# A two-layer decoder on one core: query halves in the GLA levels, norms by tile, scores on two sets of banks, a new order at the routing

**Profiler page.** The page is one execution under the profiler, slowest core; times in us unless marked ns, Lnnn a source line. Parts: engine busy times, 40 slices in busy tenths (PEclk is TensorE's granted clock), DMA queues, the critical chain, the costliest instruction groups (busy, mean ns, idle before and its releaser), DMA issues.

```text
span 323.2 us, 5396 instructions
## 1 busy us (share of the span) xinstructions
PE 280.5 (87%) x2082; PEld 216.0 (67%) x2082; DVE 189.9 (59%) x509; ACT 138.7 (43%) x255; POOL 59.8 (18%) x74
## 2 busy tenths in 40 slices
PE   8899977689996988999799997778699876779995
PEld 3599864266664667988678886456465554479994
DVE  3358996575773465566634638765666647943332
ACT  2843103247766353362632463275567722144210
POOL 4028971049000000100000000100100013750000
PEclk9999999859999799999989999997799999999999
DMA  7760008000000000000000005700000000000002
GB/s 244 276 264 0 3 4 255 3 1 0 2 3 0 2 0 0 2 0 3 0 0 2 0 3 195 325 2 0 0 2 0 2 2 1 0 2 0 2 1 67
DMA packets 4090, 13.48 MB, mean 42 GB/s; under 512 B 241, under 2 KB 2320, under 8 KB 3680
## 3 DMA queue, kind: packets, MB, share of 16 engines
q1 hardware_dynamic: 2832, 10.66, 8.6%
q0 software_dynamic: 1232, 2.47, 2.7%
HBM read 12.60 MB, written 0.52 MB: 41 GB/s over the span
## 4 chain that ended last, share of the span: by engine, by line
PE 64%; DVE 19%; ACT 8%; issue 6%; DMA 2%; POOL 1%; SPq 0%; DVEq 0%; ACTq 0%; POOLq 0%
PE banks L999 55%; PE banks L1218 4%; DVE stats L617 2%; DVE rowmax L868 2%; DVE N L632 2%; PE banks L1016 2%; DVE disp L812 2%; DVE region_c L872 2%; DMA X<-in_x 2%; PE banks L1423 1%; DVE X L933 1%; ACT region_c L443 1%; DVE moments L621 1%; ACT nT L383 1%; DVE amax L826 1%
## 5 line engine op out<-in xcount | busy, mean ns | idle before, releaser
L999 PE MATMUL banks<-region_a 128*128 128x128 f32 (+2 forms) x316 | 43.0, 288 | 0.5 <-DVE region_a L984 0.5
L999 PEld LDWEIGHTS banks<-region_a 128*128 128x128 f32 x316 | 39.8, 195 | 3.6 <-DVE region_a L984 0.8
L545 ACT ACTIVATE region_a<-banks 128x512 f32<-128x512 f32 x32 | 19.0, 598 | 46.4 <-PE banks L999 46.4
L923 DVE TENSOR_TENSOR region_a<-banks,region_a 128x512 f32<-128x512 f32 x32 | 21.7, 686 | 26.4 <-ACT region_a L545 26.2
L999 PEld LDWEIGHTS banks<-region_b,region_a 128*128 128x128 f32 x256 | 31.8, 197 | 3.5 <-issue 2.4
L999 PE MATMUL banks<-region_b,region_a 128*128 128x128 f32 x256 | 32.4, 281 | 1.8 <-DVE X L933 1.8
L1218 PE MATMUL banks<-early_sb,region_c 128*103 128x128 f32 (+1 forms) x192 | 30.3, 295 | 3.6 <-ACT region_c L443 2.0
L868 DVE TENSOR_REDUCE rowmax<-banks 128x16 f32<-128x1232 f32 x16 | 23.0, 1438 | 17.3 <-PE banks L999 17.2
L1218 PEld LDWEIGHTS banks<-early_sb,region_c 128*103 128x103 f32 (+1 forms) x192 | 24.4, 166 | 11.0 <-issue 4.0
L999 PE MATMUL banks<-xhi,whi 128*128 128x512 f32 x64 | 28.1, 439 | 1.4 <-DVE region_a L923 1.3
L999 PE MATMUL banks<-xlo,whi 128*128 128x512 f32 x64 | 25.5, 398 | 0.0
(11 more groups left out here) (166 smaller groups left out, 467.9 us busy)
## 6 DMA issues: line engine op xcount, KB each, us to landing
region_e<-in_ffn SPq DMA_DIRECT2D x1, 4096.0 KB, 12.6
region_b<-in_ffn SPq DMA_DIRECT2D x1, 3072.0 KB, 10.0
whi<-in_ffn POOLq DMA_DIRECT2D x1, 2048.0 KB, 8.7
work_sb<-in_work SPq DMA_DIRECT2D x1, 1257.0 KB, 9.6
X<-in_x SPq DMA_DIRECT2D x2, 256.0 KB, 4.3
region_a<-in_glamask SPq DMA_DIRECT2D x1, 512.0 KB, 7.1
out<-X SPq DMA_DIRECT2D x2, 256.0 KB, 2.4
early_sb<-in_early SPq DMA_DIRECT2D x1, 448.5 KB, 4.0
```

The costliest lines, as they stand in the source:

```text
L545: act.activation(gact[:, u % 2, :], bank[2 * (u % 2)][:, :], ACT.Silu).then_inc(s.act, 1)
L923: dve.tensor_tensor(hid[:, i % 2, c, :], bank[2 * (u % 2) + 1][:, :], gact[:, u % 2, :], ALU.mult).then_inc(s.hid, 1)
L999: return pe.matmul(o, lhsT=l, rhs=r, start=start, stop=stop, **kw)
```

**Old kernel.**

| | us |
|---|---|
| runs | 325.52, 328.28, 325.76; median 325.76 |
| profiled execution | 324.97, its span 323.2 |
| busy | PE 280.5 (87%), PEld 216.0, DVE 189.9 (59%), ACT 138.7, POOL 59.8 |
| chain that ended last, by engine | PE 64%, DVE 19%, ACT 8%, issue 6%, DMA 2% |
| TensorE's waits for `N` (transposes of the norm, L1016) | 10.5 in 6 waits, the longest 3.0 |
| its waits for `region_c` from L872 (scores of the next tile) | 7.0 in 5 waits, the longest 3.0 |
| DVE L868 row maximum, L872 subtraction, each x16 | 1.438 and 1.441 mean |
| DVE L632 normalised tile, x48 | 0.341 mean |

**Reference program.**

```python
x = x + L0_attn(layernorm(x))    # gated linear attention (GLA): S = exp(g)*S + k v^T, o = q S, then gate, norm, W_out
x = x + L0_xattn(ctx, ctx, layernorm(x), mask)   # 16 heads, softmax over 77 keys
x = x + L0_ffn(layernorm(x))     # top 2 of 8 experts: silu(x W1) * (x W3) @ W2, weighted by the router
x = x + L1_attn(layernorm(x))    # causal, one softmax over the whole 512x512 matrix
x = x + L1_xattn(layernorm(x), ctx, ctx, mask)
x = x + L1_ffn(layernorm(x))     # top 2 of 8, capacity 80 slots per expert and sequence: dispatch, relu MLP, combine
```

**Patch.** Seven things change. (1) GLA levels 1 to 7 multiply and copy only the query columns that the level keeps (64 of 128). (2) Each tile of a norm signals by itself, and the transposes wait tile by tile. (3) In the first cross-attention the second tile's scores go to banks 4 to 7; the second sequence's norm moves ahead of the scores. (4) The last pair of each cross-attention uses score bank 3 in place of bank 6; `headsT` has two buffers; the third pair's projection and residual move behind the last weighted sums. (5) Layer 1's attention takes banks 5 and 6 in turn and a new order, in and behind the first mixture of experts. (6) The last norm of the second sequence is done in two halves of two tiles. (7) GpSimd's weighted rows wait for all dispatch rows; the transposes of them (`dpT`) move from iterations 0 to 4 to 2 to 7 of the last FFN, and the fills ahead of it shrink. The diff, cut to its core:

```diff
-DPT_AT = [[(n // NY, n % NY) for n in range(B * NY) if n // 2 == it] for it in range(NY)]
+DPT_AT = {2: (0, 1), 3: (2, 3), 4: (4,), 5: (5, 6), 6: (7, 8), 7: (9,)}
+COMB_AT = (YT_AT, [max(6, it) for it in YT_AT])
+def score_bank(g):
+    return NG if g == 1 else 0
+def pair_bank(p):
+    return 3 if p == NPAIR - 1 else 6
+def down_bank(i):
+    return 6 if i == len(UNITS) - 1 else 4
-A_BANK = ((5, 5, 5, 5, 5, 5, 5), (5, 6, 4, 5, 6, 4, 6))
+A_BANK = ((5, 6, 5, 6, 5, 6, 5), (5, 6, 4, 5, 6, 4, 6))
-FILL_ROUTING = (12, 8, 4, 6)
+FILL_ROUTING = (6, 4, 6)
...
 # GpSimd, the end
+            pool.wait_ge(s.disp, NT)
+            pool.wait_ge(s.b_prob, B)
+            pool.wait_ge(s.pv, 2 * NPAIR)
             for j in range(NT):
-                pool.wait_ge(s.disp, j + 1)
-                if j == 0:
-                    pool.wait_ge(s.pv, 2 * NPAIR)
                 pool.tensor_tensor(
                     wdisp[:, j, :, :], disp[:, j, :, :],
...
 # VectorE: a norm, a GLA level
-                for j in range(TPB):
-                    last = dve.tensor_scalar(N[:, b * TPB + j, :], ...)
-                last.then_inc(s.normed, 1)
+                t, n = rows(k, b)
+                for j in range(n):
+                    dve.tensor_scalar(N[:, t + j, :], ...).then_inc(s.normed, TPB // n)
...
-                    dve.copy_predicated(
-                        seq(A, b).rearrange("p (j t) -> p j t", j=TPB),
-                        tile(glam, lv).rearrange("p (one t) -> p one t", one=1).broadcast_to([P, TPB, P]).bitcast(U32),
-                        bank[LEVEL_BANK[lv % 2][b]][:, :].rearrange("p (j t) -> p j t", j=TPB))
+                        dve.copy_predicated(
+                            seq(A, b).rearrange("p (j n two g) -> p j n two g", j=TPB, two=2, g=seg)[:, :, :, 1, :],
+                            glam[:, at:at + P // 2].rearrange("p (one n g) -> p one n g", one=1, g=seg).broadcast_to([P, TPB, n, seg]).bitcast(U32),
+                            bank[LEVEL_BANK[lv % 2][b]][:, 0:S // 2].rearrange("p (j n g) -> p j n g", j=TPB, g=seg))
...
 # VectorE, behind the second cross-attention
+            dve.wait_ge(s.x_res, 2 * NPAIR - 1)
+            ln_moments(LN_F1, 1, X)
+            slots_of(0)
             residual(1, NPAIR - 1)
             dve.wait_ge(s.x_res, 2 * NPAIR)
-            ln_moments(LN_F1, 1, X)
-            softmax_all(0)
+            ln_moments(LN_F1E, 1, X)
+            ln_norm(LN_F1, 1, X)
+            ln_norm(LN_F1E, 1, X)
             dispatch_rows(0, (0, 2))
-            ln_norm(LN_F1, 1, X)
-            dispatch_rows(0, (2, TPB))
             router(1, 1)
             chosen(1)
+            dispatch_rows(0, (2, 3))
+            slots_of(1)
+            dispatch_rows(0, (3, TPB))
+            dispatch_rows(1, (0, TPB))
+            softmax_all(0)
             softmax_all(1)
-            dispatch_rows(1, (0, TPB))
...
 # TensorE: transposes of a norm, a GLA level
-                pe.wait_ge(s.normed, i + 1)
...
-                for j in range(TPB):
-                    last = pe.transpose(bank[7][:, j * P:(j + 1) * P], N[:, b * TPB + j, :], ident)
+                for j in range(n):
+                    pe.wait_ge(s.normed, TPB * i + (j + 1) * TPB // n)
+                    last = pe.transpose(bank[7][:, j * P:(j + 1) * P], N[:, t + j, :], ident)
...
+                            last = mm(bank[LEVEL_BANK[lv % 2][b]][:, j * P // 2:(j + 1) * P // 2].rearrange("p (n g) -> p n g", g=seg),
+                                      tile(ks, t), tile(qp, t).rearrange("p (n two g) -> p n two g", two=2, g=seg)[:, :, 1, :])
...
 # TensorE: scores, and the order of a cross-attention
-                if g:
-                    pe.wait_ge(s.probs_ready, g)
+                if g == 1:
+                    pe.wait_ge(s.nT, LN_AT[LN_X0, 1] + 1)
+                elif g:
+                    pe.wait_ge(s.probs_ready, 1 if g == 2 else g)
...
-                if j == 0 and not sums and n:
+                if j == 0 and not sums and n and p < NPAIR - 1:
                     pe.wait_ge(s.heads_r, n)
...
-                    if i < NT:
+                    if l == 0 and i < 3:
+                        if i < 2:
+                            scores(l, 2 * i)
+                        if i == 0:
+                            ln(LN_X0, 1)
+                            scores(l, 1)
+                    elif i < NT and (l, i) != (1, 1):
                         scores(l, i)
-                    if i >= 5 and i % 2:
+                    if 5 <= i < NT and i % 2:
                         project(l, (i - 5) // 2)
...
                     if i == NT + 1:
                         for j in range(NJ):
                             weighted(l, p, j, True)
+                        project(l, NPAIR - 2)
...
 # TensorE, routing
-            warm(FILL_ROUTING[0], bank[2])
+            warm(FILL_ROUTING[0], bank[5])
             ln(LN_F1, 1, 2 * NPAIR)
-            warm(FILL_ROUTING[1], bank[2])
+            ln(LN_F1E, 1)
+            warm(FILL_ROUTING[1], bank[5])
+            turned(LN_F1E, 1)
             router(1, 1)
-            dispatch(0)
-            warm(FILL_ROUTING[2], bank[2])
-            pe.wait_ge(s.logit, 4)
+            dispatch(0, (0, 2))
+            warm(FILL_ROUTING[2], bank[6])
             positions(1)
-            warm(FILL_ROUTING[3], bank[2])
-            dispatch(1)
+            dispatch(0, (2, TPB))
+            dispatch(1, (0, TPB))
```

More of the change, by code:

```diff
@@ L46, with rows @@
 ASCALE = float(D) ** -0.5
-LN_X, LN_GLA, LN_X0, LN_F0, LN_ATT, LN_X1, LN_F1 = range(7)
+LN_X, LN_GLA, LN_X0, LN_F0, LN_ATT, LN_X1, LN_F1, LN_F1E = range(8)
 LN_AT = {kb: n for n, kb in enumerate([
     (LN_X, 0), (LN_X, 1), (LN_GLA, 0), (LN_GLA, 1), (LN_X0, 0), (LN_X0, 1), (LN_F0, 0), (LN_F0, 1),
-    (LN_ATT, 0), (LN_X1, 0), (LN_ATT, 1), (LN_X1, 1), (LN_F1, 0), (LN_F1, 1)])}
+    (LN_ATT, 0), (LN_X1, 0), (LN_ATT, 1), (LN_X1, 1), (LN_F1, 0), (LN_F1, 1), (LN_F1E, 1)])}
+def rows(k, b):
+    if b and k in (LN_F1, LN_F1E):
+        return b * TPB + (2 if k == LN_F1E else 0), 2
+    return b * TPB, TPB
 def norm_before(k, b):
+    k = LN_F1 if k == LN_F1E else k
     return max([n + 1 for (_, bb), n in LN_AT.items() if bb == b and n < LN_AT[k, b]], default=0)
+def score_bank(g):
+    return NG if g == 1 else 0
+def pair_bank(p):
+    return 3 if p == NPAIR - 1 else 6
 UNITS = [(b, e) for b in range(B) for e in range(E0)]
+def down_bank(i):
+    return 6 if i == len(UNITS) - 1 else 4
 LEVEL_BANK = ((5, 6), (7, 4))
@@ L614, in ln_moments @@
                 if i >= 2:
-                    dve.wait_ge(s.normed, i - 1)
-                for j in range(TPB):
-                    last = dve.bn_stats(stats[:, j, :], src[:, b * TPB + j, :])
+                    dve.wait_ge(s.normed, TPB * (i - 1))
+                t, n = rows(k, b)
+                for j in range(n):
+                    last = dve.bn_stats(stats[:, j, :], src[:, t + j, :])
                 last.then_inc(s.stats, 1)
                 dve.wait_ge(s.stats, i + 1)
-                for j in range(TPB):
+                for j in range(n):
                     last = dve.bn_aggr(moments[:, j, :], stats[:, j, :])
@@ L630, in ln_norm @@
                     dve.wait_ge(s.turned, norm_before(k, b))
-                for j in range(TPB):
-                    last = dve.tensor_scalar(N[:, b * TPB + j, :], src[:, b * TPB + j, :], moments[:, j, 0:1],
-                                             rstd[:, j:j + 1], ALU.subtract, ALU.mult)
-                last.then_inc(s.normed, 1)
+                t, n = rows(k, b)
+                for j in range(n):
+                    dve.tensor_scalar(N[:, t + j, :], src[:, t + j, :], moments[:, j, 0:1],
+                                      rstd[:, j:j + 1], ALU.subtract, ALU.mult).then_inc(s.normed, TPB // n)
             def ln(k, b, src):
@@ L865, in cross @@
                         dve.wait_ge(s.score, g + 1)
-                        sc = banks[:, 0:NG, 0:GK].rearrange("p m (h k) -> p m h k", h=GH)
-                        mx = rowmax[:, :].rearrange("p (m h) -> p m h", m=NG)
+                        at = score_bank(g)
+                        sc = banks[:, at:at + NG, 0:GK].rearrange("p m (h k) -> p m h k", h=GH)
+                        mx = rowmax[:, g % 2, :].rearrange("p (m h) -> p m h", m=NG)
                         dve.tensor_reduce(mx, sc, AX.X, ALU.max).then_inc(s.rmax, 1)
+                        if (l, i) == (1, 1):
+                            attention(1, 1)
+                        if (l, i) == (1, 2):
+                            attention(1, 2)
                         dve.wait_ge(s.rmax, g + 1)
@@ L925, in _ @@
                             ln_norm(LN_ATT, 0, X)
+                        if (i, c) == (E0 + 3, 0):
+                            attention(0, 0)
+                        if (i, c) == (E0 + 7, 0):
+                            dve.wait_ge(s.x_att, 1)
+                            ln_moments(LN_X1, 0, X)
                 if i >= 1:
@@ L1065, in _ @@
```

(34 more changed lines are left out.)

208 lines of the change are left out of this document (109 added, 99 removed).

**Predicted.** The prediction had TensorE busy 87% of the span, with the change acting mostly where it waits for VectorE, and once where it is saturated. Terms of 3.5 + 4.5 + 2.5 + 2 + 3 = 15.5 us gave 310.3 us, range 303 to 318.

**Effect.** Run time went down by 5.6%.

The changed kernel takes 306.08 us (median of 4 runs, 304.61 to 308.46) against 325.64 of the kernel before: a ratio of 0.9438, 95% interval 0.9336 to 0.954. Its profiled execution took 305.79 us, with a span of 303.6; 19.6 us of span are gone. Runs of the kernel before spread from 319.9 to 328.4 us with a mean granted clock from 0.973 down to 0.953, and the intervals compare the faster of them alone, so the experiments are read by stretches first and by whole times second.

The account below looks back on a forecast made before the run.

Parts of the forecast that it names:

- GLA levels: In the GLA levels, 56 matmuls losing half their columns save 5.0 us on TensorE, counted as 3.5 because of GpSimd's steps.
- Head of the first cross-attention: At that head, a second set of banks lets the second and third scores run beneath VectorE's passes: 4.5 us off.
- Transposes by tile: Transposes follow each normalised tile rather than all four; six waits of 10.5 us shrink by about 0.4 each: 2.5 us.
- Ends of the cross-attentions and layer 1's border: At both cross-attention ends and layer 1's border, one wait on heads or norm leaves each: 2 us, an estimate.
- Routing: In routing, weighted rows last and the split norm take off about 6 us; 3 are given back, net 3.
- give-back: In the last FFN, GpSimd's weighted rows now run beside VectorE's steps that feed the matmuls, and cost 3 us.
- The other side: GpSimd's rows hold VectorE in the last FFN, transposes come late, the clock drops: near 331 us; slower was given 0.04.

**Why the prediction was right, and where its terms were wrong.**

**The main cause.** TensorE waits less. Of the 19.6 us of span that went, 13.2 were its idle time (span less busy time, 42.7 to 29.5 us) and 6.4 its busy time (280.5 to 274.1), the latter mostly fewer filling matmuls in routing (13.94 to 11.25 us busy) and equal matmuls at a higher clock. By place, 7.0 of the 19.6 went net in routing and the last FFN, 7.6 in the three stretches of layer 1's attention and its border, 3.8 at the head of the first cross-attention, and 1.2 in the rest. The largest single piece is routing, which, from the last residual to the last FFN's first matmul, fell from 20.39 to 12.90 us because GpSimd's weighted rows no longer run beside the dispatch rows of VectorE, and because norm, router and positions come sooner in TensorE's order. With the rows (and two short softmax steps that they need) put back beside VectorE's, that stretch took 19.82 us and the kernel 315.08 instead of 306.08. With the rows alone moved in the kernel before, the stretch took 16.68 us; whole times, at a lower mean clock than those of before that they are set against, showed no gain (324.0 us; ratio 1.0069, 1.0015 to 1.0123). So neither part gives it alone: 3.7 us for the place of the rows, 3.8 for the rest on top of it. How those 3.8 divide among the halved norm, the order and the shorter fills stays open.

**Time and direction** came out as forecast: 306.1 us for 310.3, within 303 to 318. The terms did not, and that the sum came so close was in good part luck: they said 15.5 us in all, their stretches gave about 20, and within that the GLA levels and the transposes were about 5.5 us too large and routing, the ends and the border about 11 too small. A first load that took 1.1 us longer in the profile after (6.97 us for 5.89) took some of it back.

**GLA levels, 3.5 us forecast, 0.1 measured.** The change halves the query columns of 56 level products. The prediction took TensorE, busy 23.95 of 24.00 us, for the bound, let each product fall from a record of 281 ns to one weight load of 191 (5.0 us in all), and discounted for GpSimd. Two steps failed. The price took the length of a record for its spacing: 121 matmul records took 15.8 us together and 122 weight loads 14.8, so 131 and 121 ns each, and each product has two records (112 for 56). Even with TensorE alone in the way, going down to the weight loads would give about 1.1 us, an estimate from these rows. And the next engine stood right behind: for a level of one sequence TensorE's eight records took 8 x 131 ns = 1.05 us, GpSimd's two steps 0.677 + 0.355 = 1.03; they follow each other with few gaps before the change (9.64 of 10.52 us busy in the last ten) and almost none after (10.35 of 10.56). With all columns the chain of waits ran through TensorE's matmuls, with half it runs through GpSimd's steps, at the same pace; VectorE had no gap before either (10.52 of 10.52 us), so which of the three held the levels then is not shown. With all columns put back the levels took 25.93 us against 25.65 and the kernel 306.54 against 306.08. One of GpSimd's two steps even grew, from 0.682 to 0.839 us, as VectorE's copies shrank, while the other fell from 0.384 to 0.284.

**Head of the first cross-attention, 4.5 forecast, 3.8 measured** (14.22 to 10.41 us). The mechanism, that the next tile's scores run beneath VectorE's passes once they have banks of their own, held: with one set of score banks again the head took 15.25 us and the kernel 310.86. The same run shows more than was forecast: the end of that cross-attention, whose code it leaves alone, took 20.02 us at a clock of 0.91, against 18.39 at 1.00. So 1.6 of the 2.6 us that this end gained belong to the second set of banks, as far as one run shows.

**Transposes by tile, 2.5 forecast.** The prediction took 0.4 us off each of six waits of TensorE for a norm's tiles. Those waits fell from 10.5 to 2.0 us in all, but mostly not by this: the three longest (2.96, 2.59 and 2.28 us) stood at layer 1's border, in routing and in the threaded experts, where the order changed too. In the stretch of the GLA's norm and the first query ScalarE's copy of the three transposed norms began 0.42 to 0.53 us behind the last normalised tile, against about 0.75 before, so 0.2 to 0.3 us less each, and the stretch kept 0.45 in all. The size failed, and with it the assumption that each of the six stands on the path.

**Ends of the cross-attentions and layer 1's border, 2 us forecast as an estimate, about 9 measured.** This is the mis-sized term. The first end gave 2.6 us (1.6 of them by the clock, as said) and the second cost 1.2; the experts threaded with layer 1's attention gave 3.6, the last experts 1.8, the border 2.2. The places of one norm's transposes and of the last down product account for 1.8 and 1.3 of that: with both put back TensorE waited 1.6 us for the norm and 1.3 us for the reads of its bank, and the kernel took 309.57 us. Both waits, of 2.3 and 1.8 us, stood in the trace before; the prediction did not look for them in that stretch. At the border TensorE's waits of 2.96 us for the norm and 2.21 for VectorE's subtraction are gone and one of 1.74 for ScalarE's exponentials came; no run tests which edit did it.

**Routing, 6 off and 3 given back forecast, 7.5 and 0.5 measured.** The prediction expected GpSimd's rows, once beside the last FFN, to slow VectorE's steps there. That give-back was wrong: GpSimd's eight rows take 9.76 us beside the last FFN, and VectorE's bias steps there take 379 ns on the mean with them and 379 without. Those steps read PSUM and one column of SBUF; the dispatch rows read two SBUF operands, and took 1.60 us each (8.00 for five) beside GpSimd against 0.75 alone. The Trainium skill, "SBUF — State Buffer", section "Who interferes with whom", says that a VectorE instruction with two SBUF inputs contends with a GpSimd instruction that reads SBUF, and one with at most one SBUF input outside the two-port modes does not. Both traces agree for these steps, with the numbers just given; that it is a lock for a whole instruction, as that section has it, no run here parts from a slower sharing. A cast of 128x8 with one SBUF input was stretched too, 0.60 us beside GpSimd's rows against 0.17 without them; in which mode it ran, no run shows.

**The other side, 331 us.** The prediction's strongest way to be wrong was that GpSimd's rows hold VectorE in the last FFN and thinner fill drops the clock there. Neither came (the last FFN kept a clock of 1.00), but the clock took its part elsewhere. At the second cross-attention's end it was 0.90 against 1.00 before, and the stretch grew by 1.2 us; seven filling matmuls there brought it to 1.00, the stretch from 17.68 to 16.01, and the kernel to 304.35 us. This goes with the new order and not with chance: all five profiles with it and without the fill had 0.90 and 17.63 to 17.69 us there, both with the old order 1.00 and 16.49 or 16.50. Ahead of the fall TensorE had waited 0.26, 0.74 and 0.85 us within 6 us; the kernel before had waits of 0.26, 0.74 and 1.00 there and kept its clock, so what in the new order tipped it is not shown. A stretch mean of 0.90 is a mix of the two levels, 2.4 and 1.2 GHz: 24 equal matmuls took 1.50 us at the one and 2.61 where the other began. The Trainium skill, "TensorE: Matmul & The Clock Gate", section "What's actually happening", says that the clock is granted by how busy the engine was of late. The fill agrees: with it TensorE was busy 14.94 of 16.01 us there, without it 15.21 of 17.68 at the lower mean clock. But the kernel before was busy 13.42 of 16.49 us there and kept 1.00, so the mean over the stretch does not tell.

**What to carry to other kernels.**

Before work is moved behind other work, look at what operands its new neighbours read: GpSimd's rows doubled VectorE steps with two SBUF operands and left steps that read PSUM as they were. Before one engine's work is halved, work out what the next engine's own steps take for the same piece (here 1.03 us of GpSimd against 1.05 of TensorE for each level of a sequence), and price pipelined matmuls by their spacing, not by the length of a record. Price a forecast of many small moves by stretch and by the waits that stand in that stretch, as whole-kernel times can hide a gain of 3 us under the clock.

**What the runs showed of the hardware that was not expected.**

- The same instructions ran at different mean clocks in different executions. From the GLA's last transposed keys to the first scores, in code that is the same in all of them, five profiles (the changed kernel and four experiments) had 20.03 us at 1.00, 20.12 at 1.00, 21.27 at 0.92, 22.43 at 0.85 and 22.48 at 0.85. At the ends of both cross-attentions the clock went with the code instead: the same in every profile of one order.
- Half the columns of an fp32 matmul with 128x128 weights gave it almost no shorter record in a stage that another engine bounds: 281 ns with 128 columns, 274 with 64, and by busy time and count 131 and 128 ns from one to the next.
- GpSimd and VectorE slow each other both ways. The weighted rows took 1.70 us each (10.20 for six) beside the dispatch rows, and 1.22 (9.76 for eight) beside the last FFN.
